# Cross attention and routed expert layer: the last two routing batches two steps sooner, pads between loads, the first block table made during attention, and a reordered front

**Trace summary.** The page is one execution under the profiler, slowest core; times in us unless marked ns, Lnnn a source line. Parts: engine busy times, 40 slices in busy tenths (PEclk is TensorE's granted clock), DMA queues, the critical chain, the costliest instruction groups (busy, mean ns, idle before and its releaser), DMA issues.

```text
span 527.3 us, 19080 instructions
## 1 busy us (share of the span) xinstructions
PE 467.8 (89%) x6467; PEld 354.7 (67%) x6468; DVE 408.1 (77%) x1066; ACT 313.3 (59%) x584; POOL 235.8 (45%) x391
## 2 busy tenths in 40 slices
PE   1999967899999999999999999587488599999992
PEld 1666624566666666666766667487477599999992
DVE  6889656778998999999899897567285467777871
ACT  1677755666666666666566665245145367777770
POOL 7233311221236637365472755527457245445452
PEclk9999999999999999999999999789599899999997
DMA  8455211001011112021110391202112212222210
GB/s 266 121 157 145 55 25 21 17 19 19 18 21 42 39 23 54 17 49 36 26 50 17 75 368 40 63 22 68 45 43 81 79 56 73 68 58 67 67 57 1
DMA packets 32487, 33.87 MB, mean 64 GB/s; under 512 B 6419, under 2 KB 25750, under 8 KB 32160
## 3 DMA queue, kind: packets, MB, share of 16 engines
q1 hardware_dynamic: 28096, 24.36, 17.6%
q0 software_dynamic: 4320, 8.53, 4.6%
HBM read 19.14 MB, written 9.99 MB: 55 GB/s over the span
## 4 chain that ended last, share of the span: by engine, by line
PE 70%; DVE 12%; issue 9%; SPq 3%; DMA 2%; ACT 2%; POOL 1%; DVEq 0%; POOLq 0%
PE PS L979 12%; PE PS L992 11%; PE PS L866 10%; PE PS L879 10%; PE PS L949 5%; PE PS L958 4%; DVE MX L659 3%; PE PS L850 3%; PE PS L855 3%; PE PS L837 3%; PE PS L903 2%; PE PS L907 2%; PE PS L964 2%; PE PS L914 2%; PE PS L841 1%
## 5 line engine op out<-in xcount | busy, mean ns | idle before, releaser
L428 POOL TENSOR_TENSOR VP<-BIG,C 128x128 f32<-128x128 f32 x128 | 56.4, 463 | 128.5 <-PE PS L958 124.9
L450 POOL DMA_INDIRECT out<-SB,BIG x71 | 69.2, 975 | 79.6 <-DVE SB L810 73.2
L659 DVE TENSOR_REDUCE MX<-PS 128x16 f32<-128x1024 f32 x64 | 78.2, 1222 | 27.8 <-PE PS L879 26.4
L866 PEld LDWEIGHTS PS<-C,SB 128*128 128x128 f32 x512 | 53.6, 140 | 66.6 <-ACT SB L514 35.0
L866 PE MATMUL PS<-C,SB 128*128 128x128 f32 x512 | 83.9, 286 | 7.1 <-ACT PT L502 6.8
L979 PE MATMUL PS<-BIG,KM 128*128 128x128 f32 x568 | 83.7, 290 | 0.6 <-issue 0.2
L514 ACT ACTIVATE SB<-SB 128x1024 f32<-128x1024 f32 x64 | 67.7, 1058 | 20.8 <-DVE SB L667 19.1
L667 DVE TENSOR_TENSOR SB<-PS,MX 128x1024 f32<-128x1024 f32 x64 | 77.4, 1209 | 1.7
L992 PE MATMUL PS<-KM,SB 128*128 x568 | 77.8, 281 | 0.6 <-ACT SB L531 0.6
L979 PEld LDWEIGHTS PS<-BIG,KM 128*128 128x128 f32 x568 | 75.0, 201 | 3.5 <-issue 2.9
L443 POOL DMA_INDIRECT rows<-X,DESTI x64 | 63.7, 995 | 22.3 <-issue 15.3
(11 more groups left out here) (116 smaller groups left out, 690.1 us busy)
## 6 DMA issues: line engine op xcount, KB each, us to landing
BIG<-rows SPq DMA_DIRECT2D x71, 66.0 KB
X<-in_x SPq DMA_DIRECT2D x16, 256.0 KB, 3.3
PT<-in_ctxT SPq DMA_DIRECT2D x16, 256.0 KB, 2.8
KM<-BIG SPq DMA_DIRECT2D x256, 16.0 KB
BIG<-in_we SPq DMA_DIRECT2D x1, 2576.0 KB, 10.3
KM<-in_w SPq DMA_DIRECT2D x1, 2048.0 KB, 14.6
out<-SB,BIG POOLq DMA_INDIRECT x71, 2.2
rows<-X,DESTI POOLq DMA_INDIRECT x64
```

The lines of the kernel that those rows point to most:

```text
L428: last = nc.gpsimd.tensor_tensor(dst, v, own, ALU.mult)
L450: nc.gpsimd.indirect_dma_start(out=out, out_offset=bass.IndirectOffsetOnAxis(ap=RT[:, s.r, ID:ID + 1].bitcast(i32), axis=0), in_=YO[:, s.r ...
L659: nc.vector.tensor_reduce(MX[:, n % 2, :], sc, axis=AX.X, op=ALU.max).then_inc(mx_done, 1)
L866: last = nc.tensor.transpose(bank(4)[:, i * P:(i + 1) * P], SB[:, n % 3, hp * P:(hp + 1) * P], ident)
```

**Timings so far.**

- time, median of 3 (lowest, highest): 532.06 us (529.69, 533.06)
- the profiled execution: time, span: 529.22 us, 527.3 us
- busy share of the span: TensorE, VectorE, ScalarE, GpSimd: 89%, 77%, 59%, 45%
- 150 to 330 us (attention): TensorE, VectorE busy: 178.87, 167.02 of 180 us
- 330 to 350 us: TensorE busy, granted clock: 12.87 of 20 us, 0.74
- 362 to 380 us: TensorE busy, granted clock: 8.29 of 18 us, 0.72
- 400 to 420 us: TensorE busy, granted clock: 12.14 of 20 us, 0.94
- 450 to 510 us (expert blocks): TensorE busy: 59.82 of 60 us

**Task.**

```python
x = x + cross_attention(layernorm(x), ctx)      # 128 sequences of 64 tokens, d = 128, 16 heads of 8
xf = layernorm(x).reshape(-1, 128)              # 8192 tokens
expert_idx = argmax(xf @ Wr.T + br, axis=-1)    # 8 experts, one per token
h = relu(xf @ W1[e].T + b1[e])                  # d_ff = 512
y = h @ W2[e].T + b2[e]
x = x + y[expert_idx]
```

**Modification.**

- The inverse root of batches 6 and 7 (JS = 6 and up) is ScalarE's square root and VectorE's reciprocal, in place of the seed and the Newton steps, and their routing steps come two steps sooner (SOON = 2). The count of steps falls by two.
- SyncE writes one pad behind each of the loads 24 to 31, in place of eight pads in a row.
- The first block table is made in steps NT-6 to NT, in place of NT to NT+2; its scratch moves out of BIG, so that it needn't wait for the key spreads.
- Front: KM is cleared in eight parts behind the bias additions of stage 1, and VP behind the ninth. GpSimd issues the first key spread itself. The two small products of TensorE (bias and router) run one behind the other. The first scores come ahead of the last query product. ScalarE loads the table of the square root at the start and that of the exponential at the last root.

```diff
+JS = 6
+SOON = 2
+STEPS = NT - ST + M_OUT - SOON + ST // 2
+LAST = NT - ST + M_POS - SOON
+    def routing(self, m):
+        j = self.batch(m)
+        if j is not None and j < JS:
+            return j
+        j = self.batch(m - SOON)
+        return j if j is not None and j >= JS else None
...
             for e in range(E):
+                load_block(0)(Step(3, e, RR))
                 end = sp.value_load(CNTI[0:1, e:e + 1], min_val=0, max_val=ROWS - P)
                 sp.dma_start(rows[bass.ds(end, P), :], PADR[:]).then_inc(pads_out, 16)
-            steps(sp, 3 * RR, NB1, RR, load_block(0))
...
-            nc.gpsimd.memset(KM[:], 0.0).then_inc(zeroed, 1)
-            nc.gpsimd.memset(VP[:], 0.0).then_inc(zeroed, 1)
...
+                if n < 8:
+                    nc.gpsimd.memset(clear[:, n, :], 0.0).then_inc(zeroed, 1)
+                if n == 8:
+                    nc.gpsimd.memset(VP[:], 0.0).then_inc(vp_clear, 1)
+                    pool.wait_ge(zeroed, 4)
+                    pool.wait_ge(k_kept, 1)
+                if 8 <= n < 12:
+                    for k in range(4 * (n - 8), 4 * (n - 7)):
+                        g, j = divmod(k, HP)
+                        own = slice(SEQ * g + DK * j, SEQ * g + DK * (j + 1))
+                        pool.dma_start(KM[own, 0, j, :], KT[own, 0:GW]).then_inc(km_first, 16)
...
                 j = s.batch(M_INV[0])
-                if j is not None:
+                if j is not None and j < JS:
                     pool.wait_ge(seed_step, 4 * j + 4)
                     newton(j, 0, 6)
...
+                j = s.batch(M_SEED)
+                if j is not None and j >= JS:
+                    act.wait_ge(mv2, j + 1)
+                    need(act, inv2_done, j - JS)
+                    nc.scalar.activation(SD2[:], VAR2[:], ACT.Sqrt, bias=C[:, C_EPS:C_EPS + 1]).then_inc(sd2_done, 1)
...
-                    dve.wait_ge(inv_step, INV_STEPS * (j + 1))
+                    if j < JS:
+                        dve.wait_ge(inv_step, INV_STEPS * (j + 1))
+                    else:
+                        dve.wait_ge(sd2_done, j - JS + 1)
+                        nc.vector.reciprocal(X[:, j * ST:(j + 1) * ST, RS], SD2[:]).then_inc(inv2_done, 1)
+                        dve.wait_ge(inv2_done, j - JS + 1)
...
             def table(n):
-                if n == NT:
-                    for r in range(2):
-                        dve.wait_ge(km_in[r], 16 * H * (NG // 2))
+                if n == NT - 6:
                     dve.wait_ge(early, 1)
                     blocks_of(FULL, BASE1[:], 0.0)
+                if n == NT - 5:
                     running_sum(UPTO, FULL)
-                if n == NT + 1:
+                if n == NT - 3:
                     passed(NB1, UPTO)
+                if n == NT - 2:
...
-                if n == NT + 2:
+                if n == NT:
                     starts(NB1, GAIN)
...
-            pe.wait_ge(bo_ready, 1)
             nc.tensor.matmul(bank(7)[:, D:D + E], C[:, C_ONE:C_ONE + P], WR, start=True, stop=True).then_inc(wr_mm, 1)
...
+                if isinstance(s.n, int) and s.n == NG - 1:
+                    pe.wait_ge(km_first, 16 * H)
+                    scores(0)
                 need(pe, q_kept, s.n - 1)
                 nc.tensor.matmul(bank(2 + s.r % 2), WQ, XNT[:, s.r % 2, :], start=True, stop=True).then_inc(q_done, 1)
```

More of the change, by code:

```diff
@@ L97 @@
 RK = 2 * P + 2 * ST * E
-STEPS = NT - ST + M_OUT + ST // 2
+JS = 6
+SOON = 2
+STEPS = NT - ST + M_OUT - SOON + ST // 2
+LAST = NT - ST + M_POS - SOON
 F0 = NT + 3
@@ L190, in build @@
         HALF, Y, YY = sb("HALF", P, ST), sb("Y", P, ST), sb("YY", P, ST)
+        SD2 = sb("SD2", P, ST)
         LG, PREF = sb("LG", P, ST, E), sb("PREF", P, ST, E)
@@ L198, in build @@
         BASE1 = sb("BASE1", 1, E)
+        NB2 = NB - NB1
+        CMP = W[0:1, W_Q:W_Q + E * max(NB1, NB2)]
+        TB = W[0:1, W_BV:W_BV + 2 * NB2].rearrange("p (a n) -> p a n", a=2)
+        TE = C[0:1, C_TRI:C_TRI + 10 * E].rearrange("p (a e) -> p a e", a=10)
+        TI = C[0:1, C_ONE:C_ONE + 2 * E].rearrange("p (a e) -> p a e", a=2).bitcast(i32)
+        TABI = sb("TABI", 1, 2, 2, NB, dt=i32)
         DONE = sb("DONE", 1, E + 1)
@@ L231, in build @@
         PADR, at = big(at, RW)
[L232 to L238, removed]
         WE, at = big(at, E, WEW)
@@ L269, in build @@
         bo_mm, bo_ready, xb_done = sem("bo_mm"), sem("bo_ready"), sem("xb_done")
-        zeroed = sem("zeroed")
+        zeroed, vp_clear, warm, km_first = sem("zeroed"), sem("vp_clear"), sem("warm"), sem("km_first")
         km_in = sems("km_in", 2)
@@ L279, in build @@
         num_kept, rdx_done, wr_mm, wr_ready = (sem(n) for n in ("num_kept", "rdx_done", "wr_mm", "wr_ready"))
-        seed_step = sem("seed_step")
+        seed_step, sd2_done, inv2_done = sem("seed_step"), sem("sd2_done"), sem("inv2_done")
         id_done, xt2_done, x1t_ready = (sem(n) for n in ("id_done", "xt2_done", "x1t_ready"))
@@ L315, in _ @@
             steps(sp, 0, NG, 4, load_group, peel=4)
-            sp.wait_ge(zeroed, 2)
+            sp.wait_ge(zeroed, 8)
             def spread(s):
@@ L329, in spread @@
                         sp.dma_start(KM[own, s.r, j, :], KT[own, at]).then_inc(km_in[s.r], 16)
-            steps(sp, 0, NG, 2, spread, peel=2)
+            steps(sp, 1, NG, 2, spread, peel=2)
             for r in range(2):
-                sp.wait_ge(km_in[r], 16 * H * (NG // 2))
+                sp.wait_ge(km_in[r], 16 * H * (NG // 2 - 1 + r))
             sp.dma_start(PADR[:], pad).then_inc(padr_in, 16)
@@ L383, in _, with stage1 @@
             pool.wait_ge(bo_ready, 1)
-            def add_bias(s):
-                pool.wait_ge(xn_done, s.n + 1)
-                g = X[:, bass.ds(s.n * GT, GT), 0:D]
+            clear = KM[:].rearrange("p r h k -> p (r h k)").rearrange("p (c w) -> p c w", c=8)
+            def stage1(n):
+                pool.wait_ge(xn_done, n + 1)
+                g = X[:, n * GT:(n + 1) * GT, 0:D]
                 nc.gpsimd.tensor_tensor(g, g, BO.unsqueeze(1).to_broadcast([P, GT, D]), ALU.add).then_inc(xb_done, 1)
-            steps(pool, 0, NG, 2, add_bias)
+                if n < 8:
[9 more added lines that the diff above has]
+                        pool.dma_start(KM[own, 0, j, :], KT[own, 0:GW]).then_inc(km_first, 16)
+            for n in range(NG):
+                stage1(n)
             pool.wait_ge(v_kept, NG)
-            pool.wait_ge(zeroed, 2)
+            pool.wait_ge(vp_clear, 1)
             pool.wait_ge(id_done, 2)
@@ L429, in masks @@
                     last.then_inc(vp_done, 1)
-                j = s.batch(M_OUT)
+                j = s.routing(M_OUT)
                 if j is not None:
@@ L439, in masks @@
                 for t in range(ST):
-                    j = s.batch(M_OUT + t // 2)
+                    j = s.routing(M_OUT + t // 2)
                     if j is not None:
@@ L464, in _ @@
         def _(act):
+            act.wait_ge(warm, 1)
+            nc.scalar.activation(MX[:, 0, 0:1], MX[:, 1, 0:1], ACT.Sqrt)
             act.wait_ge(con_in, 16)
@@ L476, in keep @@
                     root(t.n, SD[:, t.r, :], MV[:, t.r, 1, :], 2, mv_done, sd_done, rstd_done)
+                if not whole and t.n == NG - 1:
+                    nc.scalar.activation(MX[:, 0, 0:1], MX[:, 1, 0:1], ACT.Exp)
                 if not whole and t.n < 1:
@@ L490, in keep @@
                 nc.scalar.activation(QT[:, bass.ds(s.n * GW, GW)], bank(2 + s.r), ACT.Identity, bias=BQK[:, 0:1]).then_inc(q_kept, 1)
-            steps(act, 0, NG + 1, 2, keep, peel=4, tail=1)
+            steps(act, 0, NG + 1, 2, keep, peel=4, tail=2)
             def softmax(s):
@@ L573, in normalise @@
                 return nc.vector.tensor_scalar(dst, src, mean, inv, ALU.subtract, ALU.mult)
+            nc.vector.memset(MX[:, 1, 0:1], 1.0).then_inc(warm, 1)
             def stage1(s):
@@ L599, in stage1 @@
                     dve.wait_ge(bo_mm, 1)
+                    dve.wait_ge(wr_mm, 1)
                     nc.vector.tensor_tensor(BO, bank(7)[:, 0:D], BO, ALU.add).then_inc(bo_ready, 1)
-                    dve.wait_ge(wr_mm, 1)
                     nc.vector.scalar_tensor_tensor(WR, bank(7)[:, D:D + E], -1.0 / D, WR, ALU.mult, ALU.add).then_inc(wr_ready, 1)
@@ L609, in stage3_early @@
             def stage3_early(s):
-                j = s.batch(M_TOP)
+                j = s.routing(M_TOP)
                 if j is not None:
@@ L623, in stage3_early @@
                     nc.vector.tensor_tensor(PREF[:], LG[:], TOP[:].unsqueeze(2).to_broadcast([P, ST, E]), ALU.is_ge).then_inc(eq_done, 1)
-                j = s.batch(M_HOT)
+                j = s.routing(M_HOT)
                 if j is not None:
@@ L634, in stage3_early @@
                     nc.vector.tensor_tensor(HOT[:, 0:ST, :], LG[:], TOP[:].unsqueeze(2).to_broadcast([P, ST, E]), ALU.is_ge).then_inc(hot_done, 1)
-                j = s.batch(M_POS)
+                j = s.routing(M_POS)
```

(37 more changed lines are left out.)

**After the run.** New time over old: 0.9548, so faster.

The changed kernel takes 507.62 us (median; 506.35 to 510.14), against 532.56 us for the kernel before in the same comparison. The ratio is 0.9548 (95% interval 0.9518 to 0.9578), which is 24.1 us of 532.56 (22.5 to 25.7).

The account below looks back on a forecast made before the run. The prediction took TensorE to bound most of the kernel, with savings mainly where it stands still. Its terms summed to 28 less 2.5, about 26 us, giving 506 us, with 497 to 516 us as the range.

Parts of the forecast that it names:

- 7 us for the wait: For the last batch VectorE waits 7.10 us for GpSimd's Newton steps, which stand behind scatters; 7 us were to go.
- 5 us for the low clock behind two long stops: After the two long stops TensorE ran at the lower granted clock for several blocks; 5 us were counted for that.
- The pads: Eight pads in a row held the row loads; of the longest load wait, 6.6 us, some 6 us were to go.
- The first table: End of attention: block table made earlier, links and load leave the path, about 5.7 us; links on VectorE may cost 1.5.
- The front: Start of the kernel and turn to attention: transposes about 2.5 us sooner, first scores about 2 us more, 4.5 in all.
- The first half: At the front the first key product waits behind a router product; taken early, the transposes start about 2.5 us sooner.
- The second half: At the turn to attention the first scores, put ahead of the last query product, save about 2 us more.
- Nothing beyond 1 us for new load waits: Scatters of 16 tiles still fill GpSimd and hold the output writes that free row buffers; only 1 us given back.

**Why the prediction was right.**

The forecast was 506 us (497 to 516) from a sum of about 26 us; 507.62 us and 24.1 us were measured. The main cause was named, but several terms were mis-sized and one step failed; that the sum came so near is in part luck. The main cause of the shorter time is that the last batch no longer waits for small operations in GpSimd's queue, 13.6 of the 24.1 us.

**The main cause: the Newton steps of the last batch, out of GpSimd's queue.** For the last batch of eight tiles GpSimd's Newton steps for the inverse root stood among its DMA issues of about 1.28 us each. VectorE waited 7.10 us for them, and TensorE, which waits for the routed logits before it writes to the same bank, stood for 8.18 us. Then it ran at the lower clock: 0.57 of full from 374 to 385 us. In the kernel before:

```profile
374.63 0.45 PE L964 MATMUL PS<-C,BIG 128*128 128x128 f32 x1 [8.18 <-issue]
374.87 1.93 PE L979 MATMUL PS<-BIG,KM 128*128 128x128 f32 x8
...
374.00:385.00 11.00, 7.78 (x43) 7.38 (x44) 5.01 (x18) 3.25 (x6) 2.98 (x4) 0.57 0.15 42
```

The last line is a stretch: its length, busy us of PE, PEld, DVE, ACT and POOL, the clock, DMA share, GB/s. With the Newton steps back and no batch sooner, and everything else as changed, the kernel takes 521.84 us (ratio 0.9804): 13.6 of the 24.1 us (10.2 to 17.0) are this one part. With ScalarE's square root but the routing steps where they were it takes 511.96 us, so that 11.0 us come from leaving out the Newton steps; the 2.7 us left for the two sooner steps are inside the uncertainty. The forecast had 7 us for the wait and 5 us for the low clock behind two long stops, of which this is one, so at most 12 in all. The reason was right, and 12 us lie within the uncertainty.

**The pads.** Eight pad writes in a row had held the load of block 24; the forecast gave 6 us. With the pads in a row again the kernel takes 512.77 us, so they are worth 4.8 us (1.9 to 7.7). The term counted the removed wait and not what the spreading costs: the last pad of the changed kernel leaves at 413.08 us, just ahead of the second table's loads, which need all pads landed, and block 32 comes 4.0 us behind block 31, where with the pads in a row it is 2.3.

**The first table.** The forecast was 5.7 us won at the first block less 1.5 us for its links in attention, 4.2 in all. In the traces, against tile 63, block 0 comes 5.5 us sooner, and the lead falls by 2.0 us between tiles 57 and 63, where the links stand on VectorE. With the table late again the kernel takes 513.02 us, 2.9 us more, with an interval that holds both 4.2 and nothing. The trace bears the mechanism out; its net size isn't settled.

**The front: 4.5 us foreseen, 3.4 measured.** The changed front alone gives 530.00 against 533.08 us, 0.9936 (0.9915 to 0.9958). No trace shows where these 3.4 us are: the trace with the changed front alone ends no sooner than the one of before, which is of an execution of 529.22 us, quicker than all seven executions of before timed beside that run (532.58 to 534.70). Whether the slower executions of before lose time to the clock at tiles 2 to 4 is open. What the traces show is how little of each half of the term lasts.

The first half, 2.5 us for a router product that no longer waits, is there at the start: the value products of the first group come at 12.59 instead of 14.75 us. But they start at the lower clock: these and the query products of the first group take 1.98 and 1.51 us, where before they took 1.17 and 1.12, and so of 2.2 us 1.0 are left in the second group (17.24 to 18.21). That isn't a firm size either: in the traces of the other runs with this front the second group starts at 17.29 to 19.09 us. In the last group but one 0.3 are left (62.53 to 62.83), and in the last TensorE is 0.35 us late (66.61 to 66.26). That last step was overlooked: ScalarE's load of the table of the exponential, put behind the last root, now stands ahead of a copy that TensorE waits for, while before it fell into a pause at 69.21 us:

```profile
62.23 1.28 ACT L501 ACT_TABLE_LOAD   x1
...
63.64 0.57 ACT L507 COPY SB<-PS 128x512 f32<-128x512 f32 x1
...
64.26 1.13 PE L905 MATMUL PS<-SB,W 128*128 128x512 f32 x2 [0.58 <-ACT SB L507]
```

All seven traces with this front have this wait of 0.57 or 0.58 us.

The second half, 2 us for the scores of tile 0 ahead of the last query product, was the step that failed: with these scores behind it again the kernel takes 507.52 us, the same as 507.62. In the traces they do bring the maximum of tile 2 forward, 7.56 us behind the last value products in place of 9.00. But the clock then fell in both traces, and tile 4 comes 17.74 us behind these products with the early scores and 17.92 without: 0.2 of 1.4 us are left. Whether this is so in every execution isn't shown.

Where the 0.7 us between the second and the last group but one went is to be seen in the timeline of the changed kernel, as GpSimd clears the last eighth of KM:

```profile
38.37 0.95 POOL L399 MEMSET KM<- 128x1024 f32 x1
38.37 0.15 DVE L586 TENSOR_TENSOR MS<-STAT 128x4 f32<-128x4 f32 x1
38.45 0.15 DVE L587 TENSOR_TENSOR MS<-STAT 128x4 f32<-128x4 f32 x1
38.63 0.71 DVE L590 TENSOR_SCALAR MV<-MS 128x4 f32<-128x4 f32 x1
```

L590 takes 0.17 us with GpSimd idle and 0.71 beside its clear, and ends with it, at 39.3 us. From 42 us on GpSimd also issues four key spreads in each group (2.1 to 2.3 us), and its bias addition comes late behind them. TensorE's value products lose their lead from the seventh group (34.40 to 35.37 us) to the eleventh (48.79 to 49.10). That VectorE's delays are the cause is argued from these rows; no run took the clears out. The same clears cost nothing where TensorE came to them later: in the trace with the Newton steps back it is 30.89 us from the second to the eleventh group (19.09 to 49.98), as in the kernel before, and 31.55 in the changed one.

The Trainium skill (Trainium Architecture — The Big Picture, What this means for kernel authors) says that the port pair which VectorE and GpSimd share is an exclusive lock and not a division of bandwidth. L590 agrees, as it ends with the clear, and so does the same operation of the kernel before beside the clear of all of KM, which ended at 7.64 us; L586 and L587 beside the same clear aren't held (0.15 us each).

```profile
0.72 6.92 POOL L374 MEMSET KM<- 128x8192 f32 x1 [0.29 <-POOLq L1045]
...
5.05 2.62 DVE L560 TENSOR_SCALAR MV<-MS 128x4 f32<-128x4 f32 x1
```

**Nothing beyond 1 us for new load waits** was too little. GpSimd's second burst of eight scatters now follows closer on the first, and the output writes behind it free the row buffers late: blocks 17 and 18 wait 2.08 and 4.20 us for their rows, and the lead falls from 16.9 us at block 16 to 13.7 at block 23, though the kernel before had stops of its own there (1.30 and 2.60 us for the rows of blocks 19 and 20). With the delay at block 32 this is some 5 us given back in the traces, an estimate (3.2 and 1.7 us). It doesn't show in the total because the stretch of the last batch gave more than was counted: the lead grows by 15.2 us from block 0 to block 16, where 12 were foreseen for wait and clock.

The four parts, each from its own run, are 13.6 + 4.8 + 2.9 + 3.4 = 24.7 us, against 24.1 measured for the whole: they add up within their uncertainty.

**What to carry to other kernels.**

Small arithmetic on an engine that also issues DMAs costs as much as the queue ahead of it: twelve operations of 0.2 us held TensorE for 8.3 us, and behind the stop 16 products at half the clock took 3.8 us in place of 2.1. Price a stop at its length and the slow stretch behind it. And when one engine gets work ahead of its turn, look at what it pushes back: the spread pads gave back 1.7 us at the second table, and the early table load of ScalarE held TensorE for 0.58 us. And a gain seen at one place of a trace need not reach the end: the early scores brought tile 2 forward by 1.4 us and left the time as it was.

**What the runs showed of the hardware.**

The same instructions ran from the maximum of tile 2 to that of tile 4 in 7.4 us in one kernel (75.35 to 82.75, Newton steps back) and in 10.2 us in another (74.17 to 84.35, the changed kernel), with the same front. TensorE stood 2.67 us ahead of the transposes in both. Only in the second did its granted clock then fall, to 0.50 from 80 to 82.5 us:

```profile
75.87 0.66 PE L916 MATMUL PS<-C,SB 128*128 128x128 f32 x4 [2.67 <-ACT PT L527]
76.46 1.74 PE L875 MATMUL PS<-KM,BIG 64*64 64x512 f32 x8
78.13 1.12 PE L916 MATMUL PS<-C,SB 128*128 128x128 f32 x4
```

and in the kernel with the Newton steps back:

```profile
77.05 0.66 PE L916 MATMUL PS<-C,SB 128*128 128x128 f32 x4 [2.67 <-ACT PT L527]
77.64 1.09 PE L875 MATMUL PS<-KM,BIG 64*64 64x512 f32 x8
78.66 0.66 PE L916 MATMUL PS<-C,SB 128*128 128x128 f32 x4
```

The four transposes take 1.12 us at half clock, which is the 1.2 GHz level, and 0.66 at full, 2.4 GHz; the fall costs 2.8 us here. The two kernels differ only behind this point, in routing, so that a start-up with stops like this one can go either way. In the other traces with this front it is 8.9 to 11.4 us from tile 2 to tile 4, and 8.9 in the one without the early scores. The traces don't show what decides it, and no run here was made for that. The Trainium skill (TensorE: Matmul & The Clock Gate, Part 1: The HAM clock gate) says that the clock is set by how busy TensorE has been recently, and names these two levels. The rows agree in the levels, and in that the fall comes behind a stretch with stops. But how busy TensorE was in that stretch doesn't tell the two kernels apart: from the first scores to the transposes behind the stop it was busy 4.73 of 8.18 us in the changed kernel (67.69 to 75.87) and 4.72 of 8.17 in the other (68.88 to 77.05), at full clock in both.
